# Attention pooling over 16 images on one core: chunks of one bank at both ends, additions of 2048 columns, and two stores split by partitions

## What was changed

Five things change together.

- Chunks: the last 1024 positions of samples 0 and 15, and the first 1024 of sample 0, become two chunks of 512 (one bank). The last 512 positions of the run are loaded by a transfer of their own. A warm-up of 6 matmuls replaces one of 12.
- Additions: all are of a whole group half, 2048 columns, rather than of 1024. ScalarE puts four groups ahead of sample 1's exponentials and two ahead of every later sample's; the others come after every second chunk. GpSimd now waits for VectorE's two urgent additions rather than for the context.
- Stores: those of the first group of samples 0 and 15 are split by halves (the second half first) rather than by columns. Those of group 5 of samples 6 and 11 are two transfers, of partitions 0 to 125 and 126 to 127.
- Loads of the last sample are issued one store earlier: after store j they wait for store j - 1.
- Buffers: the two products of a chunk signal separately, and the exponential waits for the first product of the chunk before. Several small tiles lose their second buffer, and the closing products of a sample are written in place.

```diff
--- before.py
+++ after.py
@@ -1,3 +1,4 @@
+import itertools
 import concourse.bass as bass
 from concourse import mybir
 from contextlib import ExitStack
@@ -15,33 +16,60 @@
     HALVES = C // P
     BANK = 512
     CHUNK = 1024
-    CHUNKS = H * W // CHUNK
+    PIECE = 1024
     GROUP = 2048
-    PER = GROUP // CHUNK
     GROUPS = H * W // GROUP
     TOTAL = SAMPLES * GROUPS
     SLOTS = 13
     LOGIT_BUFS = 3
     EXP_BUFS = 2
     ROUND = 2
-    LEAD = 4
-    QUEUED = 2
-    URGENT = 4
-    WARM_UPS = 12
+    URGENT = 2
+    WARM_UPS = 6
     DONE = 16
     LAST = SAMPLES - 1
     W2_AT = 10
 
+    def chunks(n):
+        size = [CHUNK] * (H * W // CHUNK)
+        if n in (0, LAST):
+            size[-1:] = [BANK, BANK]
+        if n == 0:
+            size[:1] = [BANK, BANK]
+        ends = list(itertools.accumulate(size))
+        return [(hi - w, hi) for hi, w in zip(ends, size)]
+    def chunks_before(n):
+        return sum(len(chunks(i)) for i in range(n))
+    COLUMNS = len(chunks(0))
     x_v = x.rearrange("n (h p) a b -> p n h (a b)", p=P)
     out_v = out.rearrange("n (h p) a b -> p n h (a b)", p=P)
 
 
 
     def load_in_pieces(j):
-        return j < PER or j % GROUPS == GROUPS - 1
-    def store_in_pieces(j):
+        return j < 2 or j % GROUPS == GROUPS - 1
+    def store_by_halves(j):
         return j == 0 or j == LAST * GROUPS
+    PARTS = ((0, 126), (126, P))
+    def store_in_parts(j):
+        return j in (6 * GROUPS + 5, 11 * GROUPS + 5)
+    def stores_of(j):
+        return 2 if store_by_halves(j) or store_in_parts(j) else 1
+    def queued(j):
+        return 1 if j >= LAST * GROUPS else 2
 
     def turn(j):
         return j // SLOTS + 1
@@ -50,7 +78,7 @@
         return sum(1 for i in range(j % SLOTS, j + 1, SLOTS) if load_in_pieces(i))
 
     def stores_signalled(j):
-        return DONE * sum(PER if store_in_pieces(i) else 1 for i in range(j % SLOTS, j + 1, SLOTS))
+        return DONE * sum(stores_of(i) for i in range(j % SLOTS, j + 1, SLOTS))
 
     with ExitStack() as ctx:
         def sb(name, shape):
@@ -67,12 +95,12 @@
         b2_cols = sb("b2_cols", [P, HALVES])
         w2T = sb("w2T", [P, HALVES, C])
 
-        neg_max = sb("neg_max", [P, ROUND, CHUNKS])
-        sums = sb("sums", [P, ROUND, CHUNKS])
-        pools = sb("pools", [P, ROUND, HALVES, CHUNKS])
+        neg_max = sb("neg_max", [P, COLUMNS])
+        sums = sb("sums", [P, ROUND, COLUMNS])
+        pools = sb("pools", [P, HALVES, COLUMNS])
         smalls = sb("smalls", [P, 3, ROUND])
         neg_top, total, inverse = (smalls[:, i, :] for i in range(3))
-        weights = sb("weights", [P, ROUND, CHUNKS])
+        weights = sb("weights", [P, COLUMNS])
         pooled = sb("pooled", [P, ROUND, HALVES])
         context = sb("context", [P, ROUND, HALVES])
 
@@ -96,10 +124,12 @@
         first_bank_loaded = sem("first_bank_loaded")
         slot_loaded = [sem(f"slot_loaded{s}") for s in range(SLOTS)]
         second_loaded = [sem(f"second_loaded{s}") for s in range(SLOTS)]
+        last_bank_loaded = sem("last_bank_loaded")
         slot_stored = [sem(f"slot_stored{s}") for s in range(SLOTS)]
         logits_ready = sem("logits_ready")
         min_ready = sem("min_ready")
         exp_ready = sem("exp_ready")
+        first_half_pooled = sem("first_half_pooled")
         chunk_pooled = sem("chunk_pooled")
         top_ready = sem("top_ready")
         weights_ready = sem("weights_ready")
@@ -114,56 +144,66 @@
 
         block = ctx.enter_context(nc.Block())
 
-        def resident(n, k, h, lo=0, hi=CHUNK):
-            j = n * GROUPS + k // PER
-            at = k % PER * CHUNK
-            return xs[:, j % SLOTS, h, at + lo:at + hi]
+        def resident(n, lo, hi, h):
+            at = lo % GROUP
+            return xs[:, (n * GROUPS + lo // GROUP) % SLOTS, h, at:at + hi - lo]
+        def to_add(n, g, h):
+            return xs[:, (n * GROUPS + g) % SLOTS, h, :]
 
         @block.sync
         def _(sp):
+            def piece(j, lo, hi, landed):
+                n, g = divmod(j, GROUPS)
+                sp.dma_start(xs[:, j % SLOTS, :, lo:hi],
+                             x_v[:, n, :, g * GROUP + lo:g * GROUP + hi]).then_inc(landed, DONE)
             def load(j):
-                n, g = divmod(j, GROUPS)
                 s = j % SLOTS
+                if not load_in_pieces(j):
+                    piece(j, 0, GROUP, slot_loaded[s])
+                    return
                 if j == 0:
-                    sp.dma_start(xs[:, s, :, 0:BANK], x_v[:, n, :, 0:BANK]).then_inc(first_bank_loaded, DONE)
-                    sp.dma_start(xs[:, s, :, BANK:CHUNK], x_v[:, n, :, BANK:CHUNK]).then_inc(slot_loaded[s], DONE)
-                elif load_in_pieces(j):
-                    sp.dma_start(xs[:, s, :, 0:CHUNK],
-                                 x_v[:, n, :, g * GROUP:g * GROUP + CHUNK]).then_inc(slot_loaded[s], DONE)
+                    piece(j, 0, BANK, first_bank_loaded)
+                piece(j, BANK if j == 0 else 0, PIECE, slot_loaded[s])
+                piece(j, PIECE, GROUP - BANK if j == TOTAL - 1 else GROUP, second_loaded[s])
+                if j == TOTAL - 1:
+                    piece(j, GROUP - BANK, GROUP, last_bank_loaded)
+            def wait_added(n, g, h):
+                if h == 0:
+                    sp.wait_ge(first_half_added, n * GROUPS + g + 1)
+                elif g < URGENT:
+                    sp.wait_ge(urgent_half_added, n * URGENT + g + 1)
                 else:
-                    sp.dma_start(xs[:, s], x_v[:, n, :, g * GROUP:(g + 1) * GROUP]).then_inc(slot_loaded[s], DONE)
-                if load_in_pieces(j):
-                    sp.dma_start(xs[:, s, :, CHUNK:GROUP],
-                                 x_v[:, n, :, g * GROUP + CHUNK:(g + 1) * GROUP]).then_inc(second_loaded[s], DONE)
-            def wait_added(n, k):
-                sp.wait_ge(first_half_added, n * CHUNKS + k + 1)
-                if k < URGENT:
-                    sp.wait_ge(urgent_half_added, n * URGENT + k + 1)
-                else:
-                    sp.wait_ge(second_half_added, n * (CHUNKS - URGENT) + k - URGENT + 1)
+                    sp.wait_ge(second_half_added, n * (GROUPS - URGENT) + g - URGENT + 1)
 
             def store(j):
                 n, g = divmod(j, GROUPS)
                 s = j % SLOTS
-                if store_in_pieces(j):
-                    for k in range(PER):
-                        wait_added(n, g * PER + k)
-                        sp.dma_start(out_v[:, n, :, g * GROUP + k * CHUNK:g * GROUP + (k + 1) * CHUNK],
-                                     xs[:, s, :, k * CHUNK:(k + 1) * CHUNK]).then_inc(slot_stored[s], DONE)
-                else:
-                    wait_added(n, g * PER + PER - 1)
-                    sp.dma_start(out_v[:, n, :, g * GROUP:(g + 1) * GROUP], xs[:, s]).then_inc(slot_stored[s], DONE)
+                cols = slice(g * GROUP, (g + 1) * GROUP)
+                if store_by_halves(j):
+                    for h in (1, 0):
+                        wait_added(n, g, h)
+                        sp.dma_start(out_v[:, n, h, cols], xs[:, s, h, :]).then_inc(slot_stored[s], DONE)
+                    return
+                for h in range(HALVES):
+                    wait_added(n, g, h)
+                for lo, hi in PARTS if store_in_parts(j) else ((0, P),):
+                    sp.dma_start(out_v[lo:hi, n, :, cols], xs[lo:hi, s]).then_inc(slot_stored[s], DONE)
 
             for j in range(SLOTS):
                 if j == SLOTS - 1:
                     sp.wait_ge(w2_transposed, HALVES * HALVES)
                 load(j)
+            following = SLOTS
             for j in range(TOTAL):
                 store(j)
-                if QUEUED <= j < TOTAL - SLOTS + QUEUED:
-                    sp.wait_ge(slot_stored[(j - QUEUED) % SLOTS], stores_signalled(j - QUEUED))
-                    load(j - QUEUED + SLOTS)
+                while following < TOTAL and following - SLOTS + queued(following) <= j:
+                    before = following - SLOTS
+                    sp.wait_ge(slot_stored[before % SLOTS], stores_signalled(before))
+                    load(following)
+                    following += 1
             for j in range(TOTAL - SLOTS, TOTAL):
                 sp.wait_ge(slot_stored[j % SLOTS], stores_signalled(j))
 
@@ -174,9 +214,9 @@
             nc.gpsimd.affine_select(out=identity, in_=identity, compare_op=ALU.not_equal, fill=1.0, base=0,
                                     pattern=[[-1, P]], channel_multiplier=1).then_inc(identity_made, 1)
             for n in range(SAMPLES):
-                pool.wait_ge(context_ready, n + 1)
-                for k in range(URGENT, CHUNKS):
-                    nc.gpsimd.tensor_scalar(resident(n, k, 1), resident(n, k, 1), context[:, n % ROUND, 1:2], None,
+                pool.wait_ge(urgent_half_added, (n + 1) * URGENT)
+                for g in range(URGENT, GROUPS):
```

(145 more changed lines are left out.)

## The program it belongs to

```python
# x is (16, 256, 128, 128) float32, w1 (256,), b1 (), w2 (256, 256), b2 (256,)
xf = x.reshape(n, c, h * w)
logits = jnp.einsum('ncs,c->ns', xf, w1) + b1
attn = jax.nn.softmax(logits, axis=-1)
pooled = jnp.einsum('ncs,ns->nc', xf, attn)
ctx = jnp.einsum('oc,nc->no', w2, pooled) + b2
return x + ctx[:, :, None, None]
```

## Baseline

| | us |
|---|---|
| median of 3 runs | 1291.29 (1289.82 to 1293.62) |
| profiled execution | 1292.81, span 1291.0 |
| busy: TensorE / VectorE | 1005.1 (78%) / 999.8 (77%) |
| busy: GpSimd / ScalarE | 646.8 (50%) / 580.1 (45%) |
| transferred | 537.69 MB, mean 416 GB/s over the span |

### Its profile

How to read it: one execution, slowest core, us unless ns; L and a number is a source line. 1 busy time by engine, 2 the same in 40 slices (tenths; PEclk the granted TensorE clock), 3 DMA queues, 4 the chain that set the end, 5 groups by cost and what they waited for, 6 DMA issues and landing times.

```text
span 1291.0 us, 8284 instructions
## 1 busy us (share of the span) xinstructions
PE 1005.1 (78%) x2204; PEld 443.3 (34%) x2204; DVE 999.8 (77%) x1747; ACT 580.1 (45%) x785; POOL 646.8 (50%) x198
## 2 busy tenths in 40 slices
PE   9989787878778697786887778777788787878740
PEld 5434333324233343333333333332333333333320
DVE  6989887888679777887868787787777877878660
ACT  2355453535435354453544445444353543545441
POOL 0075653908438092470925619175290752908437
PEclk9989898998989989898988989989799887998875
DMA  9989999999999999999999999999999999999969
GB/s 360 419 328 402 426 425 421 426 421 427 424 427 427 427 426 427 428 422 425 427 426 428 426 427 428 426 427 427 428 426 426 427 426 424 416 425 425 425 277 405
DMA packets 76351, 537.69 MB, mean 416 GB/s; under 512 B 5136, under 2 KB 5392, under 8 KB 15888
## 3 DMA queue, kind: packets, MB, share of 16 engines
q1 hardware_dynamic: 75344, 536.89, 99.3%
q10 hardware_dynamic: 960, 0.26, 0.1%
HBM read 268.70 MB, written 268.44 MB: 416 GB/s over the span
## 4 chain that ended last, share of the span: by engine, by line
DMA 52%; DVE 23%; PE 10%; issue 7%; POOL 6%; ACT 1%; SPq 0%; POOLq 0%; DVEq 0%
DMA xs<-in_x_dram 26%; DMA out_dram<-xs 25%; PE logits L203 8%; DVE products L299 8%; DVE exps L299 6%; DVE logits L290 6%; POOL xs L179 6%; DVE xs L333 3%; PE mapped L214 2%; DVE products L314 0%; POOLq L55 0%; ACT exps L243 0%; ACT xs L255 0%; DVE context L326 0%; SPq L134 0%
## 5 line engine op out<-in xcount | busy, mean ns | idle before, releaser
L203 PE MATMUL logits<-xs,neg_w 128*128 128x512 f32 x2048 | 972.2, 635 | 127.5 <-DMA xs<-in_x_dram 127.5
L179 POOL TENSOR_SCALAR xs<-xs,context 128x1024 f32<-128x1024 f32 x192 | 646.2, 3383 | 635.3 <-DVE context L326 635.3
L203 PEld LDWEIGHTS logits<-xs,neg_w 128*128 128x128 f32 x2048 | 411.0, 204 | 675.9 <-issue 490.5
L243 ACT ACTIVATE exps<-logits,neg_max 128x1024 f32<-128x1024 f32 x256 | 285.0, 1113 | 583.3 <-DVE logits L290 583.3
L290 DVE TENSOR_SCALAR_CACHE_REDUCE logits<-logits,neg_b 128x1024 f32<-128x1024 f32 x256 | 329.7, 1288 | 211.8 <-PE logits L203 211.8
L255 ACT ACTIVATE xs<-xs,context 128x1024 f32<-128x1024 f32 x256 | 285.4, 1137 | 99.1 <-DVE context L326 99.1
L299 DVE SCALAR_TENSOR_TENSOR products<-xs,exps 128x1024 f32<-128x1024 f32 x256 | 318.3, 1243 | 0.6
L299 DVE SCALAR_TENSOR_TENSOR exps<-xs,exps 128x1024 f32<-128x1024 f32 x256 | 313.7, 1226 | 0.0
L214 PE MATMUL mapped<-pooled,w2T 128*128 128x1 f32 x128 | 29.4, 351 | 113.2 <-DVE products L314 113.2
L214 PEld LDWEIGHTS mapped<-pooled,w2T 128*128 128x128 f32 x128 | 28.5, 328 | 126.0 <-issue 126.0
L333 DVE TENSOR_SCALAR xs<-xs,context 128x1024 f32<-128x1024 f32 x64 | 70.0, 1154 | 0.6
(11 more groups left out here) (15 smaller groups left out, 13.4 us busy)
## 6 DMA issues: line engine op xcount, KB each, us to landing
out_dram<-xs SPq DMA_DIRECT2D x126, 2048.0 KB, 27.5
xs<-in_x_dram SPq DMA_DIRECT2D x110, 2048.0 KB, 24.5
xs<-in_x_dram SPq DMA_DIRECT2D x35, 1024.0 KB, 23.0
out_dram<-xs SPq DMA_DIRECT2D x4, 1024.0 KB, 4.8
xs<-in_x_dram SPq DMA_DIRECT2D x2, 512.0 KB, 5.0
xs<-in_L_conv_w_dram ACTq DMA_DIRECT2D x1, 256.0 KB, 10.5
neg_w<-in_L_conv_w_dram ACTq DMA_DIRECT2D x1, 1.0 KB, 4.3
neg_b<-in_L_conv_b_dram ACTq DMA_DIRECT2D x1, 0.5 KB, 6.7
```

Source lines behind the costliest of these rows:

```text
L179: nc.gpsimd.tensor_scalar(resident(n, k, 1), resident(n, k, 1), context[:, n % ROUND, 1:2], None, ALU.add).then_inc(second_half_added, 1)
L203: last = nc.tensor.matmul(logits[:, c % LOGIT_BUFS, b * BANK:(b + 1) * BANK], neg_w1[:, h:h + 1].to_broadcast([P, P]), resident(n, k, h, b ...
L243: nc.scalar.activation(exps[:, c % EXP_BUFS, :], logits[:, c % LOGIT_BUFS, :], ACT.Exp, bias=neg_max[:, n % ROUND, k:k + 1], scale=-1.0, a ...
```

## On the chip

Change in run time: +0.95%.

| | before | after |
|---|---|---|
| median | 1291.29 us (1289.82 to 1293.62, 5 runs) | 1303.83 us (1299.79 to 1310.77, 5 runs) |
| ratio to before | | 1.0095, 95% interval 1.0067 to 1.0123 |
| profiled execution | 1292.81, span 1291.0 | 1310.77, span 1308.7 |
| VectorE busy | 999.8 | 1115.8 |
| GpSimd busy | 646.8 | 543.8 |

The forecast was 1286 us, between 1280.5 and 1290.5. The profiled execution is the slowest of the five, so its gaps are larger than those of the median.

A forecast was written before the change was run, and what follows sets the result against it. Transfers bound the kernel, so gains come only where the queue runs dry: 1241 + 4.4 + 34.3 + 7.6 = 1287.3 us, and about 1.3 us more between the first samples. Expected 1286 us, 8 times in 10 between 1280.5 and 1290.5.

The forecast's parts named there:

- counted as nothing, 1.2 us "at worst": Stores of 126 and 2 partitions: no cost; at worst 14 engines each carry an eighth more of two 4.9 us stores.
- the compute engines have slack: In 200 us stretches mid-run: DMA engines full at 426 to 427 GB/s, compute engines not limiting.
- Issuing the last sample's loads one store earlier: Last sample: TensorE's start on the last four chunks, at 1222.85 us, comes forward by one 2 MB transfer, 4.9 us.
- Between the first two samples the context comes about 2 us earlier: Samples 0 to 1: 2 us earlier, less 1.1 for the first store's wait; with the small hole removed, together about 1.3 us.
- The tail: Last context to end: 4.4 us waiting for VectorE's urgent additions, 34.3 for GpSimd's six, 7.6 for the last store.
- a context near 1241: Last sample's context, from loads 4.9 us earlier and 1.7 us from chunks of one bank; GpSimd started at 1247.7 before.
- The strongest way to end slower: End of run: last load no sooner, GpSimd's additions at 3.4 us per 1024 columns, giving 1298 us; slower had chance 0.06.

## Afterwards

### Why the prediction was wrong

The prediction forecast 1286 us and the kernel took 1303.8 us. Two parts of the change cost about 7 us each, and the prediction gave both no price. With both undone (GpSimd at 1024 columns, no split store) the kernel took 1289.65 us, 14.2 us less than the change and 0.23% under the kernel before in the same session (ratio 0.9977, interval 0.9966 to 0.9987).

- **The main cause, first half: the stores of 126 and 2 partitions, counted as nothing, 1.2 us "at worst".** Without them alone the change took 1296.63 us, 7.2 us less. Put alone into the kernel before, they took it from 1291.61 to 1301.78 us (ratio 1.0100). The estimate only asked how much more the fullest DMA engine would carry in those two transfers. That the queue is full nearly all the time, so that nothing behind them can make good what gets out of step, is a likely reason that it was too small, but no run shows it. Splitting the same stores into 112 and 16 partitions cost 3.3 us, so most of the price goes with the widths of 126 and 2, and the rest with any split or with widths of 112 and 16. The Trainium skill, in "DMA: Bandwidth & Descriptors", section "Why a DMA increments its semaphore by 16 and not by 1", says that a transfer uses the largest number of engines up to 16 that divides its outer dimension: 14 for 126 partitions, 2 for 2, and 16 for both 112 and 16. The runs agree in the order of the costs, but the even split wasn't free. By that rule an engine could get nine of the 126 partitions and one of the other two, ten instead of eight: an estimate of 2 x 4.9 / 4 = 2.5 us where the prediction had 1.2 at worst, and still far under the 7 to 10 measured. No view here shows the engines one by one, so the mechanism is not shown. The dips near both split stores are worth about 3 us in the profiled execution (1293.84 us, the fastest of its six); where the slower ones lose the rest stays open.
- **The main cause, second half: "the compute engines have slack", and GpSimd's 2048 columns were priced only behind the last context.** They hold up VectorE in every sample. The first product of a chunk took 1.81 us in the mean instead of 1.24, and 3.52 beside GpSimd, where a chunk took 5.80 us instead of 3.49. In the second sample VectorE had no such slack: before, it was busy 38.69 of the 40 us from 80 to 120 us. So that sample's context came at 151.3 us instead of 139.0, no store of it could be issued until then, and the transfers fell to 356 GB/s at 120 to 160 us, from 427 before, a loss of 6.7 us. With 1024 columns on GpSimd alone the context came at 141.3 us and the change took 1297.28 us, 6.5 less. The prediction had read the slack in stretches in the middle of the run, where it exists: there the same hold-ups left traffic at 426 to 427 GB/s.
- **What VectorE waits for was narrowed down by a kernel whose products read x alone,** with the weighting left out: they took 1.20 us beside the same long additions, and that kernel took 1295.82 us in its one run. The Trainium skill, in "SBUF — State Buffer", section "Who interferes with whom", states this contention, of a VectorE instruction with two inputs in that memory and a GpSimd instruction that reads it, and says of the ports that they share that whoever issues first has them for the whole instruction while the other is blocked. The first part agrees with this run. The second doesn't show as it stands: a product that began at 88.93 us, inside an addition recorded from 87.29 to 93.09, ended at 92.45, so it waited 2.3 us and not for the addition's end. With 1024 columns in the kernel before, the price was paid by GpSimd (3.38 us in the mean, 2.84 at the least) and hardly by VectorE (1.24); which side pays turned with the length. Why it turned is open.
- **Issuing the last sample's loads one store earlier was to bring the last context forward by 4.9 us.** With both costly parts undone it was worth 1.2 us (1289.65 against 1290.81 us), hardly clear of the spread, and brought that context forward by 0.4 us (1244.4 to 1244.0). The load did go ahead of a store, but traffic in the last sample fell from 426 to 390 GB/s, 5 us over 60. The sum took the rate as given. Fewer transfers waiting in the queue don't by themselves explain the fall: with the same early loads, whole stores and GpSimd's 2048 columns it was 428 GB/s. The cause stays open.
- **"Between the first two samples the context comes about 2 us earlier."** It came 0.8 us later, at 73.6 us against 72.8. VectorE works without a pause up to it, and chunks of 512 columns cost it more per column: 0.69 us for a product of 512 against 1.22 for one of 1024, 0.75 against 1.28 for a minimum.
- **The tail was about right in form.** Context to end was forecast as 46.3 us; it was 43.9 (1264.8 to 1308.7). The two urgent additions took 1.28 us each, not 2.2, and GpSimd's last six 32.6 us, not 34.3; the last store took 8.1 us, not 7.6. The prediction also took a context near 1241, and that came at 1264.8; with both costly parts undone it came at 1244.0.
- **The strongest way to end slower** was named as late loads and slow GpSimd additions at the end, and to end slower was given 6 chances in 100. The kernel did end slower, with GpSimd's additions faster than before: the harm was to the engine beside it.

### What to carry to other kernels

Before lengthening an instruction on GpSimd, look at what VectorE runs beside it: here its operations with two inputs in the on-chip memory waited, while GpSimd's instruction got shorter per column. And look for the stage in which VectorE has no idle time, not at its busy share over the run: a hold-up of 12 us in one sample of sixteen made a gap of 6.7 us in the transfers, about what the 2048 columns cost in all. In a kernel whose transfer queue is nearly always full, don't split a large transfer unevenly by partitions without measuring it: two stores out of 128, split into 126 and 2, cost 7 to 10 us here, and 3.3 split into 112 and 16. When several edits come together, undo each in the full change and also add each alone; here two costs of 7 us hid a gain of 2.9.

### What the runs showed that was not expected

- The kernel before with GpSimd's additions of 2048 columns alone took 1376.24 us, 84 us more. VectorE's additions of 1024 columns have one input, yet took 4.63 us in the mean, median 5.92, about one GpSimd addition (5.85) each. Products that read one input and also sum took 1.20 us beside GpSimd. So one input alone doesn't keep an instruction clear of GpSimd.
- The split stores widened the spread: 1293.8 to 1309.2 us with 126 and 2 partitions in the kernel before, 1292.0 to 1301.1 with 112 and 16, 1288.5 to 1295.4 without (19 runs). In the change without split stores the five runs lay within 3 us.
- DMA share can stay at 0.99 to 1.01 while traffic falls to 365 or 390 GB/s: the share alone doesn't say that the queue does its best.
